# First-chunk denominators kept whole, two weight loads cut in eight, later normalization, and dense pieces spread evenly over each pair

## Chip, cores and metric

One Trainium2 chip, eight cores. Each core computes one of the eight sequences of the batch with the same program; the cores exchange nothing. The metric is the device time in microseconds of the slowest core.

## Reference

For each sequence (2048 tokens, width 1024), with 16 heads of 64:

```python
xn = layernorm(x)                                   # no affine part
q, k, v = split(xn @ w_qkv)                         # per head, 64 wide
q, k = rotate(q), rotate(k)                         # in half of the heads
scores = q k^T / 8 + bias                           # causal; half of the heads add -|i-j|/256
s = softmax(scores) v  @ w_o
gate = softmax(xn @ gate_w.T)                       # 8 experts
lora = sum_e gate_e * lora_V_e (lora_U_e xn)        # rank 16 each
g = silu(xn @ weight.T + lora / 16)
y = x + s * g
```

## The kernel before

Tokens are cut into four **chunks** of 512 queries (c = 0 to 3) and heads into eight **pairs** (p). A **step** s = (c, p, t) handles one tile of 128 keys for one pair: scores, exponential, mask on the diagonal, product with V, and row sums ("denominators", a matmul with ones). A pair has 4c+4 steps, so there are 32, 64, 96 and 128 steps in the chunks, 320 in all.

TensorE takes two steps at a time, a **double step**: scores of the next two steps (s+2 and s+3), then a number of **pieces** of dense work, then the V products of s and s+1, then their denominators. A piece is one 128x512 product over 128 rows in four quarters of columns. Pieces make up **units**: q, k, v projections of 8 pieces, f (feed-forward) of 9, o and w (output projection) of 8 and 6, and g (gate and lora U) of 2 short ones. During a chunk the projections of the next one are made; in the last chunk f, g, o, w. Units use two PSUM banks (psF) in turn, so unit n waits until unit n-2 has been evicted by VectorE.

How many pieces have been made by step s stands in the table PIECES_BY, and UNITS_BY counts the units finished by it. **VectorE** walks over the steps in order: at step s the statistics of an x tile if s is in NORM_AT (L769 to L780), then evictions of the units up to UNITS_BY[s] (L811 to L819 with rotation, L821, L826, L840 and others), then normalizing of that x tile (at s-1 in NORM_AT, L790), then the ends of gates and sigmoids by FINISH_AT, then `normalize` of the pair before (L904) and, at the last step of a pair, `unload` (L891), which copies the V product out of PSUM. **ScalarE** walks over the same steps: exponential of step s (L718), at t = 1 the logarithm of the last pair's denominators (L702), then their inverse (L706), the inverse deviation of an x tile (L649, L652), the gate's exponential (L667), the sigmoids' tanh (L677). **SyncE** issues the DMAs in the order of the steps: transposes of normalized x (L1062), the spreading of the inverse denominators (L1074), transposes of the gate product tg (L1100), loads and stores. **GpSimd** masks the diagonal tiles (L1036) and issues the weight loads.

The denominators of a pair are summed packed into 256 columns: four row groups of 32 hold the two heads for the first and for the second 256 queries (L596). To multiply them with the 128x512 product they are spread: `spread_inverse` issues six DMAs from dn to oc, and `normalize` waits for all six. Only the last pair of all sums them directly, on 64 rows of 512 columns for each head (L584). For the last pair of the third chunk and seven of the fourth, VectorE takes the inverse (L893, L898).

The buffer dn is one, and so is oc: the logarithm of a pair waits for the `normalize` of the pair before it.

Of the kernel before, what the change touches and what calls it, by code (L numbers as in the profile page):

```python
# [12 lines left out]
D = 1024  # L13
# [158 lines left out]
FIRST_UNITS = 8  # L172
STEP0 = (0, 32, 96, 192)
NSTEP = 320
PAIR_PIECES = (40, 24, 25, 69)
FIRST = (10, 6, 6, 10)
NORM_AT = {1: 4, 3: 5, 5: 6, 7: 7, 14: 8, 18: 9, 22: 10, 26: 11, 36: 12, 44: 13, 52: 14, 60: 15}


# [1 line left out]
    return STEP0[c] + p * (4 * c + 4) + t  # L181


def pieces_in_pair(c, t):

    left = PAIR_PIECES[c] - FIRST[c]
    return FIRST[c] + left * t // (4 * c + 3)


STEPS = [(c, p, t) for c in range(NC) for p in range(NPAIR) for t in range(4 * c + 4)]  # L190
PIECES_BY = []
for c_, p_, t_ in STEPS:
    PIECES_BY.append(PROLOGUE + sum(NPAIR * PAIR_PIECES[k] for k in range(c_))
                     + p_ * PAIR_PIECES[c_] + pieces_in_pair(c_, t_))
PIECES_BY[-2:] = [UNIT_END[-1]] * 2
PIECES_BY[-4:-2] = [UNIT_END[-3]] * 2
UNITS_BY = [sum(e <= b for e in UNIT_END) for b in PIECES_BY]
NUNIT = len(UNIT_END)
UNITS = list(all_units())
# [2 lines left out]
def side_tables():  # L202

    ops = []
    finish = {}
    for n in range(FIRST_UNITS, NUNIT):
        first = sum(b <= n for b in UNITS_BY)
        if UNITS[n][0] == "f":
            ops += [(n, first + 2)]
        elif UNITS[n][0] == "g":  # L210
            finish[n] = first + 2
        elif UNITS[n][0] in ("q", "k") and pair_is_rope(UNITS[n][2]):
            finish[n] = first + 3
# [21 lines left out]


INV_AT = (1, 2)
LAST_PAIR = 8 * NC - 1
SPREAD = ((0, 0, 0, 32), (0, 32, 0, 64), (0, 96, 32, 32), (1, 0, 64, 32), (1, 32, 64, 64), (1, 96, 96, 32))


# [2 lines left out]
    return 2 if c else 1  # L244


def normalize_t(c):

    return 6 if c else 3


def diag_before(c, p, t):
# [9 lines left out]
def build():  # L262
# [173 lines left out]
    def tensor_program(tensor):  # L436
# [14 lines left out]
        def filler():  # L451
            for n, (kind, i, k) in enumerate(all_units()):
                out = psF[:, 512 * (n % 2):512 * (n % 2) + 512]
                if n >= 2:
                    tensor.wait_ge(v_fill, n - 1)
                if kind in ("q", "k"):
                    if n == 0:
                        tensor.wait_ge(a_xt, 4)
                    elif (kind, k) == ("q", 0):
                        for tile in range(4 * i, 4 * i + 4):  # L460
                            tensor.wait_ge(d_tr[tile], 16)
                    if i == 0 and k % 2 == 0:
                        tensor.wait_ge(d_wqk[2 * (k // 2) + (kind == "k")], 16)
                    for dt2 in range(DT):
                        lo = (k // 2) * 4096 + (2048 if kind == "k" else 0) + dt2 * 256 + 128 * (k % 2)
                        mm = quarters(out, wqk[:, lo:lo + 128],
                                    xnT[:, i * 4096 + dt2 * 512:i * 4096 + dt2 * 512 + 512],
                                    dt2 == 0, dt2 == DT - 1)
                        if dt2 == DT - 1:
                            mm.then_inc(pe_fill, 1)  # L470
                        yield
                elif kind == "v":
                    if i == 0:
                        tensor.wait_ge(d_wv[k], 16)
                    for dt2 in range(DT):
                        lo = 4096 * k + dt2 * 512
                        mm = quarters(out, xn_lhs(i, dt2), wv[:, lo:lo + 512],
                                    dt2 == 0, dt2 == DT - 1)
                        if dt2 == DT - 1:
                            mm.then_inc(pe_fill, 1)  # L480
                        yield
                elif kind == "g":
                    if i == 0:
                        tensor.wait_ge(d_wgu, 16)
                    for dt2 in range(DT):
                        mm = quarters(out[:, 0:GU], xn_lhs(i, dt2),
                                    wgu[:, dt2 * GU:dt2 * GU + GU],
                                    dt2 == 0, dt2 == DT - 1)
                        if dt2 == DT - 1:
                            mm.then_inc(pe_fill, 1)  # L490
                        if dt2 % 4 == 3:
                            yield
                elif kind == "f":
                    if i == 0:
                        tensor.wait_ge(d_wff, 16)
                    for dt2 in range(DT):
                        lo = dt2 * D + 512 * k
                        quarters(out, xn_lhs(i, dt2), wff[:, lo:lo + 512], dt2 == 0, False)
                        yield
                    if i == 0:  # L500
                        tensor.wait_ge(v_wvl, 1)
                    tensor.wait_ge(d_tg[i % 2], 16 * (i // 2 + 1))
                    quarters(out, tgT[:, (i % 2) * ER:(i % 2) * ER + ER],
                           wvl[:, 512 * k:512 * k + 512], False, True).then_inc(pe_fill, 1)
                    yield
                else:
                    if i == 0:
                        tensor.wait_ge(d_wo, 16)
                    pairs = range(NPAIR - 2) if kind == "w" else range(NPAIR)
                    tensor.wait_ge(v_norm, NPAIR * (i // 4) + pairs[-1] + 1)  # L510
                    for p in pairs:
                        q = (i // 4) * 4096 + p * 512 + (i % 4) * 128
# [57 lines left out]
        def denominators(s):  # L570
# [3 lines left out]
            if t == 0 and s > 0:  # L574
                if reciprocal_on_dve(m - 1):
                    tensor.wait_ge(v_oc, oc_count(m - 1) + 1)
                else:
                    tensor.wait_ge(a_den, m)
            if m == LAST_PAIR:
                home = psS if s >= NSTEP - 2 else psO  # L580
                for k in range(2):
                    lo = 1024 * (s % NP) + 512 * k
# [50 lines left out]
    def scalar_program(scalar):  # L633
# [64 lines left out]
        def log_den(m):  # L698
            scalar.wait_ge(pe_av, step_of(m // NPAIR, m % NPAIR, 4 * (m // NPAIR) + 3) + 1)
            if m >= 1:  # L700
                scalar.wait_ge(v_norm, m)
            scalar.activation(dn[:], psO[:, 512:768], AF.Ln, bias=0.0, scale=1.0).then_inc(a_den, 1)  # L702

        def inverse_den(m):
            scalar.wait_ge(a_den, m + 1)
            scalar.activation(dn[:], dn[:], AF.Exp, bias=0.0, scale=-1.0).then_inc(a_rec, 1)  # L706

        side = sigmoids()
        handled = 0
# [31 lines left out]
    def vector_program(vector):  # L741
# [216 lines left out]
        for s, (c, p, t) in enumerate(STEPS):  # L958
# [17 lines left out]
            if t == normalize_t(c) and s > 3:  # L976
# [25 lines left out]
    def gpsimd_program(gpsimd):  # L1002
# [26 lines left out]
        loaded = 0  # L1029
        for s, (c, p, t) in enumerate(STEPS):  # L1030
            if t >= 4 * c:
                pre = 128 * t - 512 * c
# [6 lines left out]
            if loaded == 0 and UNITS_BY[s] > LAST_LOW:  # L1039
                loaded = 1  # L1040
                gpsimd.wait_ge(pe_fill, LAST_LOW + 1)
                gpsimd.dma_start(wff, w_ffT).then_inc(d_wff, 16)
            if loaded == 1 and UNITS_BY[s] > LAST_HIGH:
                loaded = 2
                gpsimd.wait_ge(pe_fill, LAST_HIGH + 1)
                gpsimd.dma_start(wo, w_o).then_inc(d_wo, 16)
# [7 lines left out]
    def sync_program(sync):  # L1054
# [108 lines left out]
```

## Time and profile before

| | us |
|---|---|
| median of 3 runs | 643.42 |
| lowest, highest | 642.22, 691.9 |
| the profiled execution | 643.8 |
| its span on the slowest core (core 4) | 642.0 |
| spans of the cores | 628.9 to 642.0 |
| TensorE busy | 542.4 (84%) |
| VectorE busy | 323.1 (50%) |
| ScalarE busy | 319.6 (50%) |

The difference of 1.8 us between the profiled execution and its span lies around the program. A stretch of the trace is named by its start and end in us from the span's start. [...] The granted clock is 1.00 at 2.4 GHz and 0.50 at 1.2 GHz; a value between is a mean over the stretch.

### The profile page before, as it was taken

What the parts mean: (1) busy time and instruction counts of PE and PEld (TensorE: products, weight loads), DVE (VectorE), ACT (ScalarE), POOL (GpSimd) and SP (SyncE); (2) the same over time, 40 slices, a digit from 0 to 9 for tenths busy, and PEclk for the clock granted to TensorE, in tenths of its full rate; (3) what the DMA queues carried; (4) which work ended last, traced back from release to release, by engine and by line L of the source; (5) the groups of instructions that cost most, each with busy time, mean ns of one, the idle gap of its engine ahead of it and who ended that gap; (6) DMA issues with size and microseconds to landing.
All of it is one profiled execution on the core that took longest, in us unless ns stands there. A gap on an engine that the chain in (4) does not pass through costs nothing.

```text
span 642.0 us, 22990 instructions; the slowest of 8 cores (628.9 to 642.0 us)
## 1 busy us (share of the span) xinstructions
PE 542.4 (84%) x9188; PEld 247.0 (38%) x9188; DVE 323.1 (50%) x641; ACT 319.6 (50%) x460; POOL 70.5 (11%) x152
## 2 busy tenths in 40 slices
PE   1888694684499999999998799999999999988693
PEld 0433242231244444444443344444444444443241
DVE  6548564363237653343443124564655646464357
ACT  2122130122047676777776577655756656565350
POOL 2111010000001121011111000001010010000004
PEclk9998897976889999999999899999999999999888
DMA  8999322303212211011715401223232262220003
GB/s 199 173 216 218 87 75 68 67 1 84 71 30 52 53 35 51 19 27 27 134 34 83 82 23 36 87 79 101 66 102 86 74 225 77 86 70 6 19 3 131
DMA packets 38378, 50.66 MB, mean 79 GB/s; under 512 B 19698, under 2 KB 27762, under 8 KB 37764
## 3 DMA queue, kind: packets, MB, share of 16 engines
q1 hardware_dynamic: 35360, 36.98, 20.6%
q0 software_dynamic: 2016, 11.03, 10.4%
q8 instruction: 75, 1.23, 0.8%
q10 hardware_dynamic: 900, 1.21, 0.6%
q14 instruction: 27, 0.22, 0.1%
HBM read 40.03 MB, written 8.39 MB: 75 GB/s over the span
## 4 chain that ended last, share of the span: by engine, by line
PE 66%; DVE 10%; issue 8%; DMA 6%; SPq 5%; ACT 3%; DVEq 1%; ACTq 0%
PE psF L448 38%; PE psS L539 11%; PE psO L565 8%; PE psS L545 4%; DMA oc<-dn 4%; PE psO L596 4%; SPq L1074 3%; ACT P L718 3%; DVE rot L811 1%; DVE VA L790 1%; SPq L1062 1%; DMA tgT<-tg 1%; DMA QO<-x 1%; DVE wv L840 1%; DVE QO L904 1%
## 5 line engine op out<-in xcount | busy, mean ns | idle before, releaser
L718 ACT ACTIVATE P<-psS 128x1024 bf16<-128x1024 f32 (+1 forms) x320 | 271.4, 892 | 122.7 <-PE psS L545 62.1
L448 PE MATMUL psF<-xnT,wqk 128*32 128x512 bf16 x1536 | 130.7, 396 | 24.2 <-DVE QO L812 8.9
L449 PE MATMUL psF<-xnT,wqk 128*32 128x512 bf16 x512 | 130.2, 396 | 0.0
L539 PE MATMUL psS<-QO,KT 64*128 64x512 bf16 (+3 forms) x640 | 105.4, 357 | 15.2 <-ACT P L718 14.7
L1036 POOL TENSOR_SCALAR_AFFINE_SELECT P<-P 128x256 bf16<-128x256 bf16 x128 | 55.2, 442 | 535.1 <-ACT P L718 535.0
L565 PE MATMUL psO<-P,VA 128*32 128x512 bf16 (+3 forms) x1272 | 89.2, 357 | 0.6 <-DVE oc L891 0.6
L448 PE MATMUL psF<-wv,xnT 128*32 128x512 bf16 x768 | 65.5, 395 | 22.2 <-DVE VA L826 12.1
L448 PEld LDWEIGHTS psF<-xnT,wqk 128*32 128x32 bf16 x1536 | 49.3, 99 | 89.6 <-issue 52.7
L448 PE MATMUL psF<-wqk,xnT 128*32 128x512 bf16 x768 | 66.0, 383 | 7.1 <-DVE wv L840 4.6
L449 PE MATMUL psF<-wqk,xnT 128*32 128x512 bf16 x256 | 65.6, 384 | 0.0
L449 PE MATMUL psF<-wv,xnT 128*32 128x512 bf16 x256 | 65.2, 395 | 0.0
L448 PE MATMUL psF<-wqk,QO 128*32 128x512 bf16 x732 | 61.3, 388 | 0.9 <-DVE QO L912 0.6
L449 PE MATMUL psF<-wqk,QO 128*32 128x512 bf16 x244 | 61.1, 388 | 0.0
L596 PE MATMUL psO<-P,ones 128*32 128x256 bf16 (+1 forms) x1092 | 59.4, 272 | 0.3 <-issue 0.3
L539 PEld LDWEIGHTS psS<-QO,KT 64*128 64x128 bf16 x640 | 28.7, 94 | 68.6 <-issue 62.2
L545 PE MATMUL psS<-ramp,onex 64*128 64x512 bf16 (+3 forms) x320 | 55.1, 350 | 0.0
L904 DVE TENSOR_TENSOR QO<-oc 128x512 bf16<-128x512 f32 x31 | 22.6, 728 | 63.7 <-DMA oc<-dn 63.6
L565 PEld LDWEIGHTS psO<-P,VA 128*32 128x32 bf16 x1272 | 35.6, 99 | 36.1 <-issue 5.0
L702 ACT ACTIVATE dn<-psO 128x256 f32<-128x256 f32 x23 | 8.9, 386 | 80.5 <-DVE QO L904 79.7
L811 DVE TENSOR_TENSOR rot<-psF,trig 128x512 bf16<-128x512 f32 x32 | 22.1, 690 | 52.2 <-PE psF L449 52.1
L826 DVE CAST VA<-psF 128x512 bf16<-128x512 f32 x32 | 22.0, 689 | 50.3 <-PE psF L449 50.3
L448 PEld LDWEIGHTS psF<-wv,xnT 128*32 128x32 bf16 x768 | 24.5, 99 | 55.4 <-issue 35.6
(109 smaller groups left out, 641.7 us busy)
## 6 DMA issues: line engine op xcount, KB each, us to landing
wv<-x SPq DMA_DIRECT2D x12, 512.0 KB, 3.6
y<-wv SPq DMA_DIRECT2D x24, 256.0 KB, 2.2
QO<-x SPq DMA_DIRECT2D x8, 512.0 KB, 6.1
KT<-x SPq DMA_DIRECT2D x8, 512.0 KB, 7.4
wqk<-w_qk POOLq DMA_DIRECT2D x8, 512.0 KB, 21.3
oc<-dn SPq DMA_DIRECT2D x124, 32.0 KB, 1.9
oc<-dn SPq DMA_DIRECT2D x62, 64.0 KB, 2.3
wv<-w_v POOLq DMA_DIRECT2D x2, 1024.0 KB, 23.2
```

The source lines that it names most:

```text
L448: tensor.matmul(out[lo:lo + 32, :], weights[:, lo:lo + 32], moving, start=start, stop=stop)
L449: return tensor.matmul(out[96:128, :], weights[:, 96:128], moving, start=start, stop=stop)
L539: mm = tensor.matmul(psS[:, lo + pre:lo + 512], KT[rows, kt:kt + 128], QO[rows, q + pre:q + 512], start=True, stop=not decay)
L545: mm = tensor.matmul(psS[:, lo + pre:lo + 512], onex[rows, 128 * (p // 2):128 * (p // 2) + 128], ramp[rows, x + pre:x + 512], start=False, ...
L565: tensor.matmul(home[64 * k + e:64 * k + e + 32, pre:512], v_weights(t, p, k)[:, e:e + 32], P[:, lo + pre:lo + 512], start=(t == 0 or s == ...
L596: mm = tensor.matmul(psO[rows, 512 + skip:768], ones64[:, 0:32], P[:, lo + skip:lo + 256], start=t == 0, stop=t == 4 * c + 2 * h + 1)
L718: scalar.activation(dst[:, :, pre:512], src[:, :, pre:512], AF.Exp, bias=-M0, scale=0.125).then_inc(a_exp, 1)
L811: vector.tensor_tensor(u, src, trig[:, CW:2 * CW], ALU.mult).then_inc(v_u, 1)
L826: vector.tensor_copy(VA[:, lo:lo + 512], src).then_inc(v_fill, 1)
L904: vector.tensor_tensor(QO[:, lo:lo + 512], oc[:, 0:512], oc[:, 512:1024], ALU.mult).then_inc(v_norm, 1)
L1036: gpsimd.affine_select(blk, blk, pattern=[[0, 2], [1, 128]], base=0, channel_multiplier=-1, compare_op=ALU.is_ge, fill=0.0).then_inc(p_mas ...
L1074: sync.dma_start(oc[to:to + rows, 512 + 256 * h:768 + 256 * h], dn[at:at + rows, :]).then_inc(d_den, 16)
```

## The change

Five edits.

1. `direct_den(m)` is true for the eight pairs of the first chunk and for the last pair. For these TensorE sums the denominators directly on 512 columns, ScalarE takes logarithm and inverse in oc itself, no DMA spreads them, and `normalize` waits for ScalarE.
2. PIECES_BY is made by `level_pieces`: within a pair each double step gets so many pieces that its matmul passes (dense, scores, V products, denominators) come out even, with at least 3. Both steps of a double step now have the same entry. In the third chunk the pairs without decay get 28 pieces and those with decay 22, in place of 25 each. From the third chunk on an entry is moved to the end of a g unit if one is within 4 pieces.
3. The gate's end comes one step later (`first + 3`).
4. `normalize` of the pair before comes at t = 7 (second chunk, 4 for its first pair), 9 (third) and 8 (fourth), in place of 6.
5. The loads of w_ff and w_o are issued in eight parts each, one at every odd step, in place of one DMA each.

The pieces of each double step, before and after, for a pair without and one with decay (before, both are alike):

```
chunk 0  before 20 20                    after 20 20              / 19 21
chunk 1  before 8 5 5 6                  after 6 6 7 5            / 4 5 7 8
chunk 2  before 7 4 3 4 3 4              after 4 5 4 5 6 4        / 3 3 3 3 5 5
chunk 3  before 13 8 8 8 8 8 8 8         after (pair 6) 7 10 8 9 9 8 12 6 / (pair 5) 4 8 7 8 9 7 11 11
last pair before 13 8 8 8 8 8 4 12       after 7 8 7 8 7 8 12 12
```

```diff
-PAIR_PIECES = (40, 24, 25, 69)
-FIRST = (10, 6, 6, 10)
+PAIR_PIECES = ((40, 40), (24, 24), (28, 22), (69, 69))
+LEAST = 3
-def pieces_in_pair(c, t):
-    left = PAIR_PIECES[c] - FIRST[c]
-    return FIRST[c] + left * t // (4 * c + 3)
+def direct_den(m):
+    return m < NPAIR or m == LAST_PAIR
+def score_passes(s):
+    if s >= NSTEP:
+        return 0.0
+    c, p, t = STEPS[s]
+    return (512 - max(0, 128 * t - 512 * c)) / 512 * (2 if pair_is_decay(p) else 1)
+def value_passes(s):
+    c, p, t = STEPS[s]
+    pre = max(0, 128 * t - 512 * c)
+    den = (512 - pre) / 512 if direct_den(NPAIR * c + p) else min(256, 512 - pre) / 512
+    return (512 - pre) / 512 + den
+def level_pieces(s0, n, total):
+    work = [score_passes(s + 2) + score_passes(s + 3) + value_passes(s) + value_passes(s + 1)
+            for s in range(s0, s0 + n, 2)]
...
+    ends = [int(round(x)) for x in np.cumsum([max(LEAST, lo - w) for w in work])]
+for c_ in range(NC):
+    for p_ in range(NPAIR):
+        for end_ in level_pieces(step_of(c_, p_, 0), 4 * c_ + 4, PAIR_PIECES[c_][p_ % 2]):
+            PIECES_BY += [base_ + end_] * 2
+        base_ += PAIR_PIECES[c_][p_ % 2]
+GATE_ENDS = [e for e, u in zip(UNIT_END, all_units()) if u[0] == "g"]
+for s_ in range(STEP0[2], NSTEP - 8, 2):
+    near_ = min(GATE_ENDS, key=lambda e: abs(e - PIECES_BY[s_]))
+    if abs(near_ - PIECES_BY[s_]) <= 4 and near_ - PIECES_BY[s_ - 1] >= LEAST:
+        PIECES_BY[s_] = PIECES_BY[s_ + 1] = near_
@@ side_tables
-            finish[n] = first + 2
+            finish[n] = first + 3
@@ normalize_t
-    return 6 if c else 3
+    if c == 0:
+        return 3
+    return (4 if p == 0 else 7, 9, 8)[c - 1]
@@ tensor_program
-                        tensor.wait_ge(d_wff, 16)
+                        tensor.wait_ge(d_wff, 16 * DT)
-                        tensor.wait_ge(d_wo, 16)
+                        tensor.wait_ge(d_wo, 16 * DT)
-            if m == LAST_PAIR:
+            if direct_den(m):
@@ scalar_program: log_den, inverse_den
-            scalar.activation(dn[:], psO[:, 512:768], AF.Ln, ...).then_inc(a_den, 1)
+            if direct_den(m):
+                scalar.activation(oc[:, 512:1024], psO[:, 512:1024], AF.Ln, ...).then_inc(a_den, 1)
+            else:
+                scalar.activation(dn[:], psO[:, 512:768], AF.Ln, ...).then_inc(a_den, 1)
-            scalar.activation(dn[:], dn[:], AF.Exp, bias=0.0, scale=-1.0).then_inc(a_rec, 1)
+            den = oc[:, 512:1024] if direct_den(m) else dn[:]
+            scalar.activation(den, den, AF.Exp, bias=0.0, scale=-1.0).then_inc(a_rec, 1)
@@ vector_program: normalize
-            vector.wait_ge(d_den, 96 * (m + 1))
+            if direct_den(m):
+                vector.wait_ge(a_rec, m + 1)
+            else:
+                vector.wait_ge(d_den, 96 * (m - NPAIR + 1))
@@ gpsimd_program
-                gpsimd.dma_start(wff, w_ffT).then_inc(d_wff, 16)
+            if s % 2 and ff_parts < DT and UNITS_BY[s] > LAST_LOW:
+                if ff_parts == 0:
+                    gpsimd.wait_ge(pe_fill, LAST_LOW + 1)
+                lo = D * ff_parts
+                gpsimd.dma_start(wff[:, lo:lo + D], w_ffT[:, lo:lo + D]).then_inc(d_wff, 16)
+                ff_parts += 1
+            elif s % 2 and o_parts < DT and UNITS_BY[s] > LAST_HIGH:
... (w_o in the same way)
@@ sync_program
-            if t == inverse_t(c) + 1 and s > 3:
+            if t == inverse_t(c) + 1 and s > 3 and not direct_den(NPAIR * c + p - 1):
```

## Rows read from the trace of the kernel before

**Rows 1.** The page: span, TensorE, and its granted clock in forty slices.

```profile
span 642.0 us, 22990 instructions; the slowest of 8 cores (628.9 to 642.0 us)
PE 542.4 (84%) x9188; PEld 247.0 (38%) x9188; DVE 323.1 (50%) x641; ACT 319.6 (50%) x460; POOL 70.5 (11%) x152
PEclk9998897976889999999999899999999999999888
```

**Rows 2.** Sums over stretches, the first row naming the columns.

```profile
core 4: us, PE busy (x) PEld busy (x) DVE busy (x) ACT busy (x) POOL busy (x), PEclk, DMA share, GB/s
390.64:586.30 195.66, 184.64 (x3444) 86.57 (x3441) 108.51 (x222) 118.85 (x155) 12.41 (x29) 1.00 0.28 90
38.40:67.95 29.55, 24.36 (x401) 11.55 (x401) 21.61 (x48) 6.84 (x18) 3.45 (x9) 0.94 0.98 203
67.95:178.96 111.01, 70.86 (x1104) 32.00 (x1104) 51.64 (x106) 19.61 (x43) 8.93 (x23) 0.81 0.27 63
81.44:97.95 16.51, 16.34 (x298) 7.95 (x296) 11.92 (x26) 4.95 (x10) 2.60 (x6) 0.99 0.23 65
178.96:268.17 89.21, 88.08 (x1499) 40.27 (x1498) 48.81 (x95) 57.90 (x88) 14.46 (x32) 0.99 0.18 41
281.42:296.37 14.95, 14.95 (x244) 6.36 (x240) 5.43 (x10) 10.93 (x14) 2.31 (x6) 1.00 0.09 21
325.18:338.74 13.56, 13.05 (x222) 5.74 (x218) 6.76 (x15) 10.82 (x14) 2.07 (x6) 1.00 0.09 22
338.74:356.86 18.12, 15.54 (x267) 6.67 (x265) 5.13 (x15) 11.17 (x15) 2.42 (x6) 1.00 0.63 104
356.86:375.68 18.82, 14.64 (x219) 5.87 (x218) 4.49 (x7) 10.93 (x14) 1.28 (x4) 0.91 0.25 46
586.30:624.40 38.10, 32.11 (x475) 13.22 (x476) 17.39 (x32) 18.24 (x23) 1.57 (x4) 0.91 0.04 10
```

**Rows 3.** Who waited for whom between 36 and 180 us: total, times, longest.

```profile
ACT dn L702 <- DVE QO L904: 69.4, 6, 15.3
DVE QO L904 <- DMA oc<-dn: 37.5, 5, 9.2
```

**Rows 4.** Timeline from 96 to 112 us, VectorE, SyncE's queue and TensorE.

```profile
99.72 0.81 DVE L790 TENSOR_SCALAR VA<-QO,mvv 128x1024 bf16<-128x1024 f32 x1
...
102.59 3.71 SPq L1074 DMA_DIRECT2D oc<-dn  x6
...
107.67 0.69 DVE L904 TENSOR_TENSOR QO<-oc 128x512 bf16<-128x512 f32 x1 [7.15 <-DMA oc<-dn]
...
109.91 0.61 PE L448 MATMUL psF<-xnT,wqk 128*32 128x512 bf16 x3 [8.32 <-DVE QO L821]
```

**Rows 5.** Timeline from 49 to 55 us, VectorE and TensorE.

```profile
50.01 0.69 DVE L773 BATCH_NORM_STATS2 stats<-QO 128x6 f32<-128x512 f32 x1
...
51.89 0.69 DVE L821 CAST KT<-psF 128x512 bf16<-128x512 f32 x1
...
54.59 0.68 DVE L891 COPY oc<-psO 128x512 f32<-128x512 f32 x1
...
53.73 0.23 PE L539 MATMUL psS<-QO,KT 64*128 64x128 bf16 x2 [2.53 <-ACT P L718]
```

**Rows 6.** DMAs issued between 340 and 365 us, KB each, us to landing.

```profile
wqk<-w_o POOLq DMA_DIRECT2D x1, 2048.0 KB, 16.8
oc<-dn SPq DMA_DIRECT2D x4, 32.0 KB, 10.8
```

**Rows 7.** Who waited for whom between 391 and 624 us.

```profile
ACT gu L667 <- DVE gu L835: 22.9, 15, 2.7
ACT rot L677 <- DVE QO L883: 15.5, 3, 7.0
...
PE psF L448 <- DMA tgT<-tg: 5.0, 3, 2.5
...
PE psF L448 <- DVE wv L840: 4.6, 8, 0.8
```

More of the change, by code:

```diff
@@ L181, in step_of @@
     return STEP0[c] + p * (4 * c + 4) + t
-def pieces_in_pair(c, t):
-    left = PAIR_PIECES[c] - FIRST[c]
-    return FIRST[c] + left * t // (4 * c + 3)
 STEPS = [(c, p, t) for c in range(NC) for p in range(NPAIR) for t in range(4 * c + 4)]
-PIECES_BY = []
-for c_, p_, t_ in STEPS:
-    PIECES_BY.append(PROLOGUE + sum(NPAIR * PAIR_PIECES[k] for k in range(c_))
-                     + p_ * PAIR_PIECES[c_] + pieces_in_pair(c_, t_))
+LAST_PAIR = 8 * NC - 1
+def direct_den(m):
[13 more added lines that the diff above has]
+            for s in range(s0, s0 + n, 2)]
+    lo, hi = 0.0, 200.0
+    for _ in range(60):
+        level = (lo + hi) / 2
+        if sum(max(LEAST, level - w) for w in work) > total:
+            hi = level
+        else:
+            lo = level
+    ends = [int(round(x)) for x in np.cumsum([max(LEAST, lo - w) for w in work])]
+    ends[-1] = total
+    return ends
+PIECES_BY = []
+base_ = PROLOGUE
+for c_ in range(NC):
[3 more added lines that the diff above has]
+        base_ += PAIR_PIECES[c_][p_ % 2]
 PIECES_BY[-2:] = [UNIT_END[-1]] * 2
 PIECES_BY[-4:-2] = [UNIT_END[-3]] * 2
+GATE_ENDS = [e for e, u in zip(UNIT_END, all_units()) if u[0] == "g"]
[3 more added lines that the diff above has]
+        PIECES_BY[s_] = PIECES_BY[s_ + 1] = near_
 UNITS_BY = [sum(e <= b for e in UNIT_END) for b in PIECES_BY]
@@ L237 @@
 INV_AT = (1, 2)
-LAST_PAIR = 8 * NC - 1
 SPREAD = ((0, 0, 0, 32), (0, 32, 0, 64), (0, 96, 32, 32), (1, 0, 64, 32), (1, 32, 64, 64), (1, 96, 96, 32))
@@ L244, in inverse_t, with normalize_t @@
     return 2 if c else 1
-def normalize_t(c):
-    return 6 if c else 3
+def normalize_t(c, p):
+    if c == 0:
+        return 3
+    return (4 if p == 0 else 7, 9, 8)[c - 1]
 def diag_before(c, p, t):
@@ L701, in log_den @@
                 scalar.wait_ge(v_norm, m)
-            scalar.activation(dn[:], psO[:, 512:768], AF.Ln, bias=0.0, scale=1.0).then_inc(a_den, 1)
+            if direct_den(m):
+                scalar.activation(oc[:, 512:1024], psO[:, 512:1024], AF.Ln, bias=0.0, scale=1.0).then_inc(a_den, 1)
+            else:
+                scalar.activation(dn[:], psO[:, 512:768], AF.Ln, bias=0.0, scale=1.0).then_inc(a_den, 1)
         def inverse_den(m):
             scalar.wait_ge(a_den, m + 1)
-            scalar.activation(dn[:], dn[:], AF.Exp, bias=0.0, scale=-1.0).then_inc(a_rec, 1)
+            den = oc[:, 512:1024] if direct_den(m) else dn[:]
+            scalar.activation(den, den, AF.Exp, bias=0.0, scale=-1.0).then_inc(a_rec, 1)
         side = sigmoids()
@@ L902, in normalize @@
             vector.wait_ge(v_oc, oc_count(m))
-            vector.wait_ge(d_den, 96 * (m + 1))
+            if direct_den(m):
+                vector.wait_ge(a_rec, m + 1)
+            else:
+                vector.wait_ge(d_den, 96 * (m - NPAIR + 1))
             vector.tensor_tensor(QO[:, lo:lo + 512], oc[:, 0:512], oc[:, 512:1024],
@@ L975, in vector_program @@
                 reciprocals(NPAIR * c + p - 1, INV_AT.index(t))
-            if t == normalize_t(c) and s > 3:
+            if t == normalize_t(c, p) and s > 3:
                 normalize(NPAIR * c + p - 1)
@@ L1027, in gpsimd_program @@
         gpsimd.dma_start(wvl[:], w_vlT).then_inc(d_wvl, 16)
-        loaded = 0
+        ff_parts = o_parts = 0
         for s, (c, p, t) in enumerate(STEPS):
@@ L1038, in gpsimd_program @@
                                      fill=0.0).then_inc(p_mask, 1)
-            if loaded == 0 and UNITS_BY[s] > LAST_LOW:
-                loaded = 1
-                gpsimd.wait_ge(pe_fill, LAST_LOW + 1)
-                gpsimd.dma_start(wff, w_ffT).then_inc(d_wff, 16)
[L1043 to L1046, printed above, removed]
+            if s % 2 and ff_parts < DT and UNITS_BY[s] > LAST_LOW:
[5 more added lines that the diff above has]
+            elif s % 2 and o_parts < DT and UNITS_BY[s] > LAST_HIGH:
+                if o_parts == 0:
+                    gpsimd.wait_ge(pe_fill, LAST_HIGH + 1)
+                lo = D * o_parts
+                gpsimd.dma_start(wo[:, lo:lo + D], w_o[:, lo:lo + D]).then_inc(d_wo, 16)
+                o_parts += 1
         for i, k in FINAL_POOL:
```

## Prediction

> **What bounds the kernel now.** I read the page first: TensorE is busy 84% of a span of 642.0 us, VectorE and ScalarE half of it, and the slices of the granted clock dip to 7 and 6 of ten between 80 and 176 us [rows 1]. So TensorE sets the pace, and about 100 us of idle time is the prize. Then the sums over stretches say where it lies. From 178.96 to 268.17 us, the second chunk, TensorE is busy 88.08 of 89.21 us at clock 0.99: nothing to win. From 67.95 to 178.96, most of the first chunk, it is busy 70.86 of 111.01 us at a mean clock of 0.81, between its two levels of 1.2 and 2.4 GHz [rows 2]. Then the waits of the first chunk: VectorE stands 37.5 us before L904 until the DMAs into oc land, up to 9.2 us at a time, and ScalarE 69.4 us for L904 [rows 3]. The timeline of one such case shows the chain: VectorE ends the x tile at 100.5, SyncE issues the six spreading DMAs from 102.59 to 106.30, L904 starts at 107.67 after 7.15 us of waiting, the eviction queued behind it comes next, and TensorE, whose psF bank was not free, starts again at 109.91 after 8.32 us [rows 4]. An engine that is half idle stops the one that is the bound, since its queue holds the evictions behind a transfer.
>
> **First chunk, stalls removed.** Between 67.95 and 178.96 lie eleven double steps (of steps 8 to 28). Three of them, 81.44 to 97.95, had no stall: 16.51 us, so 5.50 each, at clock 0.99 [rows 2]. With no DMA before L904 all eleven go at this pace: 60.5 us. Direct denominators add 0.75 of a pass of 512 columns per pair (2.5 in place of 1.75). A piece is such a pass, and a double step of 5.50 us holds 20 of them and some 4.5 passes of the rest, so a pass is 0.22 us and the eleven double steps gain 0.9 us. 111.0 - 61.4 = **49.6 us less**. Each ScalarE instruction on denominators becomes twice as wide, a few tenths of a us on an engine that is busy 19.61 of 111.01 us: nothing. What is next late is VectorE: 11.92 busy of the 16.51 us of the undisturbed stretch, 72%, and I walked its queue through steps 14 to 28 with these instruction times and found it at most some tenths of a us late. Bounds: 41 (two of the steps' worth of VectorE queueing per pair) to 50.
>
> **First chunk, first four double steps.** Here the new table costs something. x tiles 4 to 7 have their statistics at odd steps 1, 3, 5, 7. Before, the pieces were spread over both steps of a double step, so the statistics at 50.01 ran between evictions. Now every unit of a double step belongs to its even step, so statistics of an odd step queue behind all its evictions and the normalizing of the tile before. ScalarE's inverse deviation waits for the statistics and stands ahead of the next exponential, and that one holds up the scores: the wait was 2.53 us already at 53.73 [rows 5]. After the last unit of a double step VectorE now does a rotation or a copy (both together 51.89 to 54.59, 2.7 us [rows 5]; the rotation 2.1), the normalizing (0.81 [rows 4]) and the statistics (50.01 to 51.9). With 0.5 us for the two small ScalarE instructions, up to 0.8 for the exponential and 0.2 for the semaphores, that is some 6 us from the end of the unit. TensorE has about 1 us of its own work to put beside it, and the last unit ends up to 1 us before the double step does. Three waits of about 4.7 us, 14.2 us together, stand against 3.8 us now: 10.4 more. After such waits the array runs at the lower level for a while (clock 0.94 over this stretch, 0.81 over the stalled one [rows 2]), which I take as 1.5 us in two more cases. **13.5 us more**; bounds 6 (the waits overlap the evictions better than I walked) and 17.
>
> **First chunk's end and second chunk.** The stretch 178.96 to 268.17 still holds one slow first double step and 1.1 us of idle time [rows 2]. With `normalize` at the last step and no eight-piece double step after a unit boundary, **2 less** (0 to 3).
>
> **Third chunk, loads.** The pairs from 338.74 to 375.68 take 18.12 + 18.82 = 36.94 us. One pair of each kind that nothing disturbed, 281.42 to 296.37 and 325.18 to 338.74, takes 14.95 + 13.56 = 28.51 [rows 2]. The extra 8.4 us have two causes that the change touches. The w_o load takes 16.8 us, and the spreading DMAs issued beside it 10.8 [rows 6], where 1.4 lay between the last issue and L904 in the first chunk [rows 4], so L904 at t = 6 waits and evictions behind it too; and the gate unit in mid double step makes ScalarE wait. An eighth of the load is 16.8/8 = 2.1 us, one every double step of 2.3 to 2.5 us (a sixth of the undisturbed pairs), and L904 now comes six steps (some 7 us) after the spreading is issued. GpSimd's queue gains fourteen issues between masks, at SyncE's price 3.71/6 = 0.62 us each [rows 4]; a mask is wanted only after the next scores and at least three pieces, 5 passes or 1.1 us, which hides one. **8.4 less**, bounds 5 and 9. The Trainium skill has a rule that speaks against this edit (DMA: Bandwidth & Descriptors, "Queues, rings and completion order"): each DMA engine takes turns between queue rows packet by packet. By it SyncE's transfers would never stand behind the whole load, cutting it in eight would change nothing, and the stalls would stay. The rows speak for standing behind it [rows 6].
>
> **Third chunk, levelling.** A pair without decay is limited by ScalarE (10.82 of 13.56 us busy, and a handover before each exponential), one with decay by TensorE (14.95 of 14.95) [rows 2]. Moving three pieces over gives 4 x 3 x 0.22 = 2.6 us of TensorE work to where it may have room. But the count of passes leaves out ScalarE's logarithm and inverse in the first double steps, which seven pieces cover now and three or four won't: about 0.4 us a pair, 3.2 us. **1 less**; bounds 3 more, 3 less.
>
> **Fourth chunk, seven pairs.** From 390.64 to 586.30 TensorE is idle 195.66 - 184.64 = 11.0 us [rows 2]. Its waits are short and all hang on a gate unit: it needs the bank of the f unit before (8 times, 4.6 us), it waits for the transposed tg (5.0 us with the last pair), and ScalarE stands 22.9 us for the gate's maximum ahead of exponentials [rows 7]. With the gate unit at the end of a double step, V products, denominators and scores (over a us) lie between it and the next f unit, and a step later ScalarE finds the maximum ready. I leave 2 us, since the first gate, whose product is needed two double steps later, now ends a step later. **9 less** (4 to 11.5). The even table itself brings nothing here: no double step with eight pieces is near ScalarE's pace.
>
> **Last pair.** 586.30 to 624.40 takes 38.10 us, 6.0 idle, at clock 0.91 [rows 2]. One cause is the transposed tg, the other ScalarE standing up to 7.0 us for the end of a sigmoid [rows 7], which VectorE does behind an eviction of the following double step; with both steps alike in the table the sigmoid's end no longer falls behind it. Against it, the last two double steps hold 12 pieces each. **5 less** (1 to 7).
>
> **Sum.** -49.6 + 13.5 - 2 - 8.4 - 1 - 9 - 5 = -61.5. Against the profiled execution's own 643.8 us (0.4 over the median) this gives **582**. All bad ends, -41 + 17 - 0 - 5 + 3 - 4 - 1 = -31, give 613; all good ends 566. They won't fall together, and I cut the upper one to 605 and let the lower one reach 564. A difference of 2%, some 13 us, is what can be told from no change; the least of these gains is over twice that.
>
> **Rivals.**
> *The statistics cost nothing, or the clock does not fall for them*: TensorE's waits there stay near today's 3.8 us. For it: the eviction times are means, and small shifts decide whether the exponential waits. Then 13.5 becomes about 2, and the time is 571. Chance 0.12, inside the range.
> *VectorE becomes the bound of the first chunk*: it is at 72% of the undisturbed stretch, and with everything of a double step queued at its even step each heavy one could hold a bank up by 1.5 us. Eleven double steps give 16 more: 598. Against it: two light steps follow each heavy one. Chance 0.12.
> *The loads in eight parts still hold up the spreading*, as by the packet rule, or because parts come back to back: the 8.4 are not won, and twice 3 us come on top since both loads now overlap two pairs' spreading: 597. Chance 0.06; the later `normalize` speaks against it.
> *The clock yields*: today the array rests in a third of the first chunk on all cores; without rests all eight run dense from 38 to 560 us. If the granted clock then fell to 0.81, the mean of the stalled stretch [rows 2], about 490 dense us would become 600, and the time 690, slower than now. It decides from a clock of about 0.88, where 490/0.88 takes back the 61.5 and 5 more. Against it: 0.99 over the 89.21 us of the second chunk, with all cores as dense [rows 2]. Chance 0.02. The Trainium skill (TensorE: Matmul & The Clock Gate, "Seeing it yourself") states such a cap, 13/16 of the full clock once three cores of a die run dense matmuls; the dense stretches of this trace don't agree with it.
> *The direct denominators don't reach the wait*, because L904 stays late for another reason, such as ScalarE's inverse behind a blocked logarithm: then the 49.6 fail and the statistics still cost 13.5, the other terms give 25.4, and the time is 643.8 - 11.9 = 632, within 2%. Chance 0.02: ScalarE's 69.4 us of waiting for L904 [rows 3] end with the DMA before that L904.
> The forecast itself has 0.66. Faster by over 2%: 0.96; within 2%: 0.02; slower: 0.02.
>
> **What would show it.** No wait of L904 for a DMA before 180 us, and double steps of 5.5 us from step 8 on. Waits of TensorE for ScalarE of 4 to 5 us in the first three double steps, with VectorE's statistics ending just before. The step from first to second chunk near 144 us instead of 179. Pairs of 13.6 and 14.5 us throughout the third chunk, and spreading DMAs that land within 5 us. No wait of 0.6 us after a gate unit in the fourth, and its first seven pairs within 187 us. A clock of 0.98 or more in the dense stretches. The prediction is wrong if VectorE's queue, not TensorE, sets the first chunk, or if the clock gives way.

## The result, and the profile after

| | us |
|---|---|
| before, beside it | 642.22 median (641.61 to 643.42) |
| after | 611.55 median (610.15 to 612.38) |
| ratio | 0.952, 95% interval 0.949 to 0.955 |
| forecast | 582, range 564 to 605 |

Faster by 5%, about half of what was forecast, and outside the range. In some executions of eight of the fourteen kernels of this document, cores of one die or of both are granted a lower mean clock (down to 0.80) and the time is up to 12% longer; these are left out of every median, range and ratio given here. The span fell from 642.0 to 609.5 us, 32.5 us against 61.5. The rows below are sums over stretches of the kernel after (columns as in [rows 2]), cut at the same events as the stretches of before: start of the dense pieces of double steps 0, 8 and 30, start of the third chunk's pieces, of the fourth chunk's and the last pair's scores, and of the last twelve pieces.

```profile
core 6: us, PE busy (x) PEld busy (x) DVE busy (x) ACT busy (x) POOL busy (x), PEclk, DMA share, GB/s
38.60:83.28 44.68, 27.85 (x409) 12.15 (x409) 24.00 (x52) 7.66 (x19) 3.27 (x9) 0.84 0.74 138
83.28:149.14 65.86, 63.16 (x1122) 29.94 (x1120) 49.53 (x102) 21.47 (x42) 8.85 (x23) 0.98 0.35 74
149.14:250.49 101.35, 88.94 (x1498) 40.17 (x1497) 48.54 (x94) 57.63 (x88) 13.06 (x32) 1.00 0.15 36
250.49:370.88 120.39, 115.24 (x1858) 49.10 (x1857) 40.50 (x81) 87.24 (x113) 22.35 (x48) 0.99 0.35 55
370.88:562.60 191.72, 184.96 (x3482) 86.66 (x3478) 109.44 (x225) 117.81 (x154) 11.65 (x28) 1.00 0.30 91
562.60:591.35 28.75, 28.16 (x443) 11.77 (x441) 17.02 (x31) 18.59 (x24) 1.58 (x4) 1.00 0.05 13
591.35:609.50 18.15, 7.28 (x132) 3.23 (x128) 12.99 (x19) 1.64 (x4) 6.46 (x5) 0.87 0.33 117
```

| stretch | before | after | difference | forecast |
|---|---|---|---|---|
| first four double steps | 29.55 | 44.68 | +15.1 | +13.5 |
| the next eleven | 111.01 | 65.86 | -45.2 | -49.6 |
| end of first, and second chunk | 89.21 | 101.35 | **+12.1** | **-2** |
| third chunk | 122.47 | 120.39 | -2.1 | -9.4 |
| fourth, seven pairs | 195.66 | 191.72 | -3.9 | -9 |
| last pair | 38.10 | 28.75 | -9.4 | -5 |
| tail | 17.60 | 18.15 | +0.6 | 0 |

The first chunk went much as foreseen, gain and loss. The second, where I saw "nothing to win", lost 12 us where 2 had been forecast as a gain; that is 14 of the 29 us missed.

**The first chunk's loss.** Timeline after, 48 to 60 us, VectorE, ScalarE and TensorE:

```profile
53.28 0.43 DVE L866 TENSOR_TENSOR QO<-QO,rot 128x512 bf16<-128x512 bf16 x1
53.63 0.81 DVE L837 TENSOR_SCALAR VA<-QO,mvv 128x1024 bf16<-128x1024 f32 x1
54.35 0.69 DVE L820 BATCH_NORM_STATS2 stats<-QO 128x6 f32<-128x512 f32 x1
...
56.36 0.20 ACT L692 ACTIVATE mvv<-mvv 128x1 f32<-128x1 f32 x1 [9.26 <-DVE mvv L827]
...
58.06 0.29 PE L582 MATMUL psS<-QO,KT 64*128 64x128 bf16 x2 [6.06 <-ACT P L765]
```

Rotation, normalizing, statistics, ScalarE's deviation, exponential, scores: one behind the other. The statistics that started at 50.01 [rows 5] start at 54.35, and TensorE waits 6.06 us, not 2.53. There are four such waits up to 83 us, of 1.7, 6.1, 4.3 and 4.8 us; before, the four were 1.3, 2.5, 0.4 and 0.9.

**The second chunk's loss.** Timeline after, 160 to 186 us, at two places:

```profile
170.59 0.69 DVE L858 TENSOR_TENSOR rot<-psF,trig 128x512 bf16<-128x512 f32 x1 [3.52 <-PE psF L492]
...
172.69 0.69 DVE L820 BATCH_NORM_STATS2 stats<-QO 128x6 f32<-128x512 f32 x1
...
174.71 0.20 ACT L692 ACTIVATE mvv<-mvv 128x1 f32<-128x1 f32 x1 [3.85 <-DVE mvv L827]
...
175.89 0.67 PE L582 MATMUL psS<-QO,KT 64*128 64x512 bf16 x4 [1.97 <-ACT P L765]
...
178.59 0.69 DVE L858 TENSOR_TENSOR rot<-psF,trig 128x512 bf16<-128x512 f32 x1 [2.46 <-PE psF L492]
...
180.69 0.69 DVE L954 TENSOR_TENSOR QO<-oc 128x512 bf16<-128x512 f32 x1
181.48 0.69 DVE L938 COPY oc<-psO 128x512 f32<-128x512 f32 x1
...
181.47 0.39 ACT L748 ACTIVATE dn<-psO 128x256 f32<-128x256 f32 x1 [3.10 <-DVE QO L954]
...
182.32 0.40 PE L608 MATMUL psO<-P,VA 128*32 128x512 bf16 x4 [1.65 <-DVE oc L938]
```

At the first place the statistics (step 44) stand behind a rotation that the table moved from the double step of t = 0 to that of t = 2: these hold four and five pieces where eight and five were. At the second, a rotation at the pair's very end stands ahead of `normalize` (L954) and `unload` (L938), so ScalarE waits 3.10 us to read the denominators and TensorE 1.65 us to write V products. Over the whole stretch TensorE waits 8.3 us for ScalarE and 3.8 us for `unload`, 12.1 of the 12.4 us in which it is not busy (101.35 - 88.94); before, it was idle for 1.1 us.

**The third chunk's loads.** GpSimd's queue after, 284 to 345 us, then the DMAs issued between 322 and 345 us (KB each, us to landing):

```profile
291.70 0.55 POOL L1093 DMA_DIRECT2D wqk<-w_ffT  x1 [11.83 <-ACT P L765]
...
294.49 2.68 POOL L1093 DMA_DIRECT2D wqk<-w_ffT  x5
...
326.39 2.68 POOL L1099 DMA_DIRECT2D wqk<-w_o  x5 [2.91 <-PE psF L492]
```

```profile
wqk<-w_o POOLq DMA_DIRECT2D x8, 256.0 KB, 7.0
oc<-dn SPq DMA_DIRECT2D x4, 32.0 KB, 5.7
```

The parts don't come one every double step. Where no mask holds GpSimd, five leave in 2.68 us. Still, the spreading lands in 5.7 us, not 10.8 [rows 6] (both are medians of the 32 KB DMAs; the last of the six lands after 6.8 us, before after 11.8).

### The profile page after: what moved, and what is told of

It is laid out like the page before. It is cut to its first block, busy times and chain, and to the rows that moved or that the text cites. A ratio compares the mean times of both kernels' runs of the same rounds, so it can differ in the third digit from the quotient of the medians.

```text
span 609.5 us, 23012 instructions; the slowest of 8 cores (605.3 to 609.5 us)
## 1 busy us (share of the span) xinstructions
PE 536.2 (88%) x9220; PEld 244.3 (40%) x9220; DVE 323.2 (53%) x641; ACT 321.2 (53%) x460; POOL 75.7 (12%) x166
## 4 chain that ended last, share of the span: by engine, by line
PE 68%; DVE 9%; issue 8%; DMA 7%; ACT 5%; SPq 1%; DVEq 1%; ACTq 0%; POOLq 0%
PE psF L491 41%; PE psS L582 11%; PE psO L608 8%; ACT P L765 4%; PE psS L588 4%; PE psO L639 4%; DMA wv<-w_v 3%; DMA tgT<-tg 2%; DVE rot L858 2%; DMA KT<-x 1%; DVE QO L954 1%; PE psO L627 1%; DVE rot L863 1%; PE psF L492 1%; DVE stats L820 1%
## 5 line engine op out<-in xcount | busy, mean ns | idle before, releaser
L582 PE MATMUL psS<-QO,KT 64*128 64x512 bf16 (+3 forms) x640 | 104.1, 351 | 32.5 <-ACT P L765 32.0
L1086 POOL TENSOR_SCALAR_AFFINE_SELECT P<-P 128x256 bf16<-128x256 bf16 x128 | 52.9, 425 | 495.4 <-ACT P L765 495.3
L608 PE MATMUL psO<-P,VA 128*32 128x512 bf16 (+3 forms) x1272 | 87.5, 350 | 7.2 <-DVE oc L938 6.8
L491 PEld LDWEIGHTS psF<-xnT,wqk 128*32 128x32 bf16 x1536 | 49.6, 99 | 69.1 <-issue 33.2
L491 PE MATMUL psF<-wv,xnT 128*32 128x512 bf16 x768 | 62.5, 383 | 3.2 <-DMA wv<-w_v 2.1
L491 PE MATMUL psF<-wqk,xnT 128*32 128x512 bf16 x768 | 64.5, 380 | 0.6 <-DVE wv L887 0.6
L492 PE MATMUL psF<-wqk,xnT 128*32 128x512 bf16 x256 | 64.1, 381 | 0.0
L492 PE MATMUL psF<-wv,xnT 128*32 128x512 bf16 x256 | 62.3, 383 | 0.0
L491 PE MATMUL psF<-wqk,QO 128*32 128x512 bf16 x732 | 60.1, 380 | 0.9 <-DVE QO L962 0.6
L492 PE MATMUL psF<-wqk,QO 128*32 128x512 bf16 x244 | 59.8, 380 | 0.0
L639 PE MATMUL psO<-P,ones 128*32 128x256 bf16 (+1 forms) x996 | 52.6, 269 | 0.0
L608 PEld LDWEIGHTS psO<-P,VA 128*32 128x32 bf16 x1272 | 34.8, 97 | 42.1 <-issue 13.9
L492 PEld LDWEIGHTS psF<-xnT,wqk 128*32 128x32 bf16 x512 | 45.2, 100 | 0.1
L491 PEld LDWEIGHTS psF<-wv,xnT 128*32 128x32 bf16 x768 | 24.3, 97 | 34.7 <-issue 14.2
L639 PEld LDWEIGHTS psO<-P,ones 128*32 128x32 bf16 x996 | 28.6, 97 | 21.5 <-issue 0.5
```

The lines of the kernel that those rows point to most:

```text
L491: tensor.matmul(out[lo:lo + 32, :], weights[:, lo:lo + 32], moving, start=start, stop=stop)
L492: return tensor.matmul(out[96:128, :], weights[:, 96:128], moving, start=start, stop=stop)
L582: mm = tensor.matmul(psS[:, lo + pre:lo + 512], KT[rows, kt:kt + 128], QO[rows, q + pre:q + 512], start=True, stop=not decay)
L608: tensor.matmul(home[64 * k + e:64 * k + e + 32, pre:512], v_weights(t, p, k)[:, e:e + 32], P[:, lo + pre:lo + 512], start=(t == 0 or s == ...
L639: mm = tensor.matmul(psO[rows, 512 + skip:768], ones64[:, 0:32], P[:, lo + skip:lo + 256], start=t == 0, stop=t == 4 * c + 2 * h + 1)
```

## Experiments

The first column is the median time of each kernel's executions. The others are stretches of the profiled execution, each the median of the eight cores; chunks are cut here at their first exponential, which is half a us or so from the cuts above, and the start and the last 19 to 21 us are left out. The profile rows below are of the slowest core, where a stretch can be some us longer than the median: a short fall of the granted clock on that core is often what makes it the slowest. "before" had 642.3 beside e1 to e4, 645.4 beside e5 to e8, and an unusually long 653.5 beside e9 to e12, so those four are compared with each other.

| | us | 1st chunk | 2nd | 3rd | 4th, 7 pairs | last pair |
|---|---|---|---|---|---|---|
| before | 642.2 | 140.5 | 89.0 | 120.6 | 196.6 | 35.2 |
| after | 611.6 | 112.4 | 101.3 | 120.0 | 191.8 | 24.0 |
| e1 direct denominators alone | 597.5 | 96.5 | 88.7 | 120.4 | 196.4 | 35.1 |
| e2 after, even statistics | 594.3 | 93.8 | 103.0 | 120.7 | 192.2 | 24.0 |
| e3 after, normalize at 6 | 612.8 | 112.3 | 101.3 | 121.0 | 191.8 | 24.0 |
| e4 after, old table | 597.4 | 97.5 | 92.5 | 118.0 | 195.5 | 33.9 |
| e5 e2, old table in 2nd chunk | 584.8 | 93.9 | 92.7 | 120.1 | 191.3 | 24.0 |
| e6 e2, normalize at 5 | 588.9 | 93.8 | 97.3 | 119.7 | 191.3 | 24.0 |
| e7 after, one DMA per load | 615.6 | 112.5 | 101.3 | 122.4 | 191.2 | 24.0 |
| e8 before, loads in parts | 639.4 | 141.1 | 88.6 | 117.7 | 196.7 | 33.9 |
| e9 combined | 576.2 | 93.8 | 88.9 | 116.0 | 191.3 | 24.0 |
| e10 e9, few gate ends | 579.1 | 94.6 | 88.9 | 116.0 | 197.1 | 24.0 |
| e11 e9, gate at first + 2 | 599.2 | 94.0 | 88.9 | 117.5 | 214.0 | 24.0 |
| e12 e9, normalize at 6 | 578.6 | 93.8 | 88.9 | 115.9 | 194.5 | 24.0 |

**e1.** The kernel before with edit 1 of the change and no other.

> The kernel before with the direct denominators of the first chunk alone (edit 1). Theory A (queue order: the new table puts VectorE's statistics, normalize and unload behind all evictions of a double step, and this eats half of the gain): the eleven double steps from 8 to 28 fall from 111 us to 61 to 66, nothing is added in the first four (29.5 us) or in the second chunk (89.2 us), so 593 to 600 us, faster than the whole change. Rival B (the whole change's other edits are worth what they add): the direct denominators alone give less than the whole change, 612 to 620 us.

Measured: ratio 0.930 (0.926 to 0.935), 45 us less than before and 14 less than the whole change. The first and second chunk of e1:

```profile
35.59:134.32 98.73, 88.99 (x1540) 42.01 (x1539) 73.88 (x155) 31.29 (x62) 12.82 (x32) 0.97 0.57 117
134.32:223.03 88.71, 87.16 (x1506) 40.10 (x1504) 48.72 (x95) 58.55 (x89) 14.47 (x32) 1.00 0.16 39
```

One edit of five is worth more than all five: the other four together cost 14 us. Theory A holds, rival B falls.

**e2.**

```diff
-NORM_AT = {1: 4, 3: 5, 5: 6, 7: 7, 14: 8, ...}
+NORM_AT = {2: 4, 4: 5, 6: 6, 8: 7, 14: 8, ...}
```

> The whole change with the statistics of x tiles 4 to 7 at steps 2, 4, 6, 8 in place of 1, 3, 5, 7, so that they stand ahead of the evictions of their double step. Theory A: TensorE's waits for ScalarE in the first three double steps (1.7, 6.1, 4.3, 4.8 us) vanish with their slow clock, 10 to 14 us less than the whole change, 598 to 601 us. Rival B (VectorE simply has too much work there, whatever the order): the waits move to psF banks and at most 3 us go, 609 us.

Measured: ratio 0.924 (0.921 to 0.928), 17 us less than after, more than the 10 to 14 of theory A. First chunk and second of e2:

```profile
37.06:130.84 93.78, 85.43 (x1537) 41.06 (x1535) 73.98 (x155) 31.55 (x62) 12.62 (x32) 1.00 0.62 126
130.84:236.60 105.76, 93.82 (x1501) 41.40 (x1500) 48.53 (x94) 57.63 (x88) 13.01 (x32) 0.95 0.14 32
```

VectorE does the same 74 us of work as in e1 in a shorter chunk, at full clock: its order was the trouble, not its load, and rival B falls. TensorE's waits for ScalarE at the beginning of the chunk fall from 18.4 us (after, 36 to 91 us) to 1.5 us (37 to 80 us). The 105.76 us of the second chunk belong to this core, with clock 0.95; six of the eight cores take 102.9 or 103.0 at 0.98.

**e3.**

```diff
-    return (4 if p == 0 else 7, 9, 8)[c - 1]
+    return (4 if p == 0 else 6, 9, 8)[c - 1]
```

> The whole change with normalize back at t = 6 in the second chunk (pairs after the first). Theory A (in the second chunk the table is the cause, the late normalize adds its own 0.6 us ahead of unload): 3 to 5 us less than the whole change. Rival C (the late normalize alone holds up unload and the logarithm, and is all of the 12 us that the second chunk grew by): 10 to 12 us less.

Measured: 612.8 (609.6 to 615.3), ratio 0.953 (0.948 to 0.958), no gain, and the second chunk at 101.3 as in after; the 3 to 5 us of theory A and the 12 of rival C both failed. I had overlooked that with an even table all evictions of a double step stand at its even step: t = 6 and t = 7 lie behind the same rotation. So this run says nothing of the late normalize; e5, e6 and e9 do.

**e4.** After, with the table and `pieces_in_pair` of before, 25 pieces in each pair of the third chunk, and the gate's end at first + 2, which by my reading of the queues that table needs; first + 3 with it was not run.

> The whole change with the table of pieces of before (25 pieces in every pair of the third chunk, entries for each step) and the gate's end at first + 2, which that table needs; direct denominators, load parts and later normalize stay. Theory A: first four double steps back at 29 to 30 us (15 less than the whole change), second chunk back near 90 us (8 to 12 less), the fourth chunk and the last pair lose what the even table gave (8 to 12 more): 592 to 600 us. Rival C (the late normalize made the second chunk longer): second chunk stays at 100 us, 603 us or more.

Measured: ratio 0.930 (0.926 to 0.933), 597.4 us as theory A expected. The first chunk is back at 97.5, the second at 92.5, so rival C falls as the cause of most of it; the fourth and the last pair lose 3.7 and 9.9. The even table, with the moved entries and the later gate, gives some 12 us at the end of the kernel (2 us of those 13.6 go into a longer tail) and takes 26 at its beginning and middle (14.9, 8.8 and 2.0).

**e5.** e2 with the old table in the second chunk alone.

> The whole change, statistics of tiles 4 to 7 at even steps as in e2, and the table of before in the second chunk alone. Theory A (in the second chunk the even table puts rotations of a double step ahead of unload, of the statistics and so of ScalarE's exponentials): that chunk takes 90 to 93 us instead of 105.8 in e2 and the total is 579 to 584 us. Rival C (the late normalize is the cause there, which the first three-part comparison could not separate, since with an even table t = 6 and t = 7 lie behind the same evictions): 100 us or more for the chunk, 590 us or more.

Measured: ratio 0.906 (0.903 to 0.909), 584.8, just above what A expected. The second chunk takes 92.7 where e2 has 103.0, so the table was 10.3 us of it; 4.0 over e1 remain. Rival C falls as the whole cause.

**e6.** e2 with this edit:

```diff
-    return (4 if p == 0 else 7, 9, 8)[c - 1]
+    return (4 if p == 0 else 5, 9, 8)[c - 1]
```

> As e2, with normalize at t = 5 in the second chunk, ahead of the last double step's evictions; even table kept. Theory A: what stands before unload is now a rotation of 2.1 us alone, ScalarE's logarithm no longer waits for normalize; 3 to 6 us less than e2 (588 to 591 us). Rival C (late normalize is the whole cause): the second chunk falls to 91 us, total 580 us. A loss would mean that the spreading DMAs land after t = 5.

Measured: ratio 0.912 (0.909 to 0.915), 588.9, 5.4 less than e2 as theory A expected: with `normalize` ahead of the last evictions the second chunk falls from 103.0 to 97.3, not to 91. Rival C falls.

**e7** and **e8**: after with w_ff and w_o in one DMA each, and before with the parts alone.

> The whole change with w_ff and w_o loaded by one DMA each. The prediction held that the parts and the later normalize win 8.4 us in the third chunk. Theory A (the later normalize alone covers the landing, and GpSimd issues five parts in one burst anyway): within 2 us of the whole change, third chunk 119 to 123 us. Rival D (the parts matter): the pair after the w_o load takes 19 us instead of 14.4, third chunk 4 to 5 us longer, 616 us.

> The kernel before with the loads in eight parts alone. Theory A (parts go out in bursts of five and normalize stays at t = 6): pairs 5 and 6 of the third chunk, 17.9 and 19.0 us, lose at most 2 us together: 640 to 643 us. Rival D (parts alone remove the stall): pair 6 falls to 14 us, 636 to 638 us.

Measured: e7 0.954 (0.950 to 0.957), 615.6 us; on its slowest core the third chunk takes 125.4 where after has 120.9, and its pair p = 6 19.1 against 14.4. e8 0.992 (0.989 to 0.996), within 2% of before; that pair takes 15.0 against 19.0 on the slowest core and 13.8 on the other seven. DMAs of e7 between 328 and 345 us, beside the w_o load:

```profile
wqk<-w_o POOLq DMA_DIRECT2D x1, 2048.0 KB, 17.2
oc<-dn SPq DMA_DIRECT2D x4, 32.0 KB, 11.1
```

In e7 theory A fell and rival D came true. In e8 rival D's mechanism came true (the stall of p = 6 goes), but its total of 636 to 638 did not: 639.4 lies nearer to A's 640 to 643. So cutting the loads takes away the stall, worth 4 to 5 us on the cores that have it, also with the late normalize and although the parts leave in bursts. The cores differ: in e7 the single load lands after 13.9 to 14.5 us on cores 0, 3, 4 and 6, the last spreading DMA beside it after 8.8 to 9.1, and p = 6 takes 14.4 to 14.8, undisturbed; on cores 1, 2, 5 and 7 it is 16.3 to 17.2, 11.1 to 12.0 and 18.0 to 19.1. The time is that of the slowest core, so it has the whole stall. But p = 5 keeps 16.6 to 18.2 us in all these kernels, against 14.7 for an undisturbed pair with decay.

**e9.** After with even statistics, the old table in the second and third chunk, `normalize` at t = 6 in the second, and entries moved to a gate's end in the fourth chunk alone.

> All that the runs so far point to: the whole change with statistics of tiles 4 to 7 at even steps, the table of before (25 pieces each) in the second and third chunk, normalize back at t = 6 in the second; the even table with its gate ends stays in the first and fourth. Theory A, adding up stages: second chunk 89 us as in e1 (94 in e5), third 118 as in e4 (119 in e5), the rest as in e5: 576 to 580 us. If the late normalize in the second chunk costs nothing, or stages don't add up, 583 us or more.

Measured: 576.15 us (575.8 to 576.7), 35 us or 6% less than after, within what theory A expected. The ratio to the before beside it, 0.880 (0.873 to 0.887), is flattered by that long before; against 642.2 it would be 0.897. Second, third and fourth chunk:

```profile
133.52:222.43 88.91, 87.37 (x1508) 40.25 (x1507) 48.73 (x95) 58.52 (x88) 14.47 (x32) 1.00 0.17 38
222.43:338.39 115.96, 112.75 (x1862) 49.15 (x1860) 40.87 (x81) 87.36 (x114) 22.57 (x48) 1.00 0.32 58
338.39:529.66 191.27, 186.02 (x3498) 86.94 (x3500) 110.21 (x229) 118.75 (x157) 11.77 (x29) 1.00 0.28 91
```

Stages add up. The second chunk is at 88.9 on every core, so with the old table the late `normalize` was the other 3.6 to 3.8 us of it (92.5 in e4, 92.7 in e5).

**e10.** Entries are moved to a gate's end from step 288 on only: `range(STEP0[3] + 96, ...)`.

> As e9, with entries moved to a gate's end only from step 288 on (three gates in place of all but one), so that ten gate units lie in mid double step again. If the moved entries are what gained in the fourth chunk (0.7 us of bank wait per gate), its seven pairs take 6 to 8 us more, 584 us. If the even table alone did it, within 2 us of e9.

Measured: 579.1, but the executions differ: 578.8, 579.1 and, the profiled one, 584.4. In that one the fourth chunk takes 197.1 (194.9 to 198.2 by core) against 191.3 in e9. TensorE's waits for the bank of the f unit, in e10 from 342 to 543 us and in e9 from 350 to 570 us:

```profile
PE psF L497 <- DVE wv L893: 3.5, 7, 0.6
```

```profile
PE psF L497 <- DVE wv L893: 0.6, 1, 0.6
```

The moved entries take these waits away, and without them the fourth chunk is back where the old table has it (195.5 in e4), so the even table as such shows no gain in those seven pairs. What they are worth in time is less sure: 3 us by two executions, 8 by the profiled one.

**e11.**

```diff
-            finish[n] = first + 3
+            finish[n] = first + 2
```

> As e9, with the gate's end at first + 2 again. If ScalarE's wait for the gate's maximum ahead of an exponential held TensorE up (about 0.4 us a gate), the fourth chunk takes 4 to 6 us more, 583 us. If the step only delays the transposed product, it gets 1 to 2 us faster by the two stalls for tgT.

Measured: 599.2, 23 us more than e9, several times what was expected. Waits of e11 and of e9 between 350 and 570 us:

```profile
PE psS L588 <- ACT P L771: 20.8, 15, 2.0
ACT gu L716 <- DVE gu L888: 37.2, 14, 3.4
```

```profile
PE psS L588 <- ACT P L771: 2.7, 7, 0.5
ACT gu L716 <- DVE gu L888: 26.0, 14, 3.1
```

A gate unit at the end of a double step's pieces has its maximum ready too late for first + 2: ScalarE stands before the exponential of s + 3, and TensorE's scores behind it, up to 2.0 us at each of 15 places. Edit 2 with its moved entries needs edit 3.

**e12.** `normalize` at t = 6 in the third and fourth chunk too.

> As e9, with normalize at t = 6 in the third and fourth chunk too, so only the loads in parts protect it. Theory A: spreading DMAs land 5 to 6 us after issue beside the load parts, so pairs 5 and 6 of the third chunk lose 3 to 4 us, and the fourth chunk, with both steps alike in the table, 0 to 2 more: 581 to 584 us. If the parts alone were enough, no difference.

Measured: 578.6, 2.4 more than e9. The third chunk does not change (115.9), so there the parts alone were enough, and theory A's 3 to 4 us for pairs 5 and 6 fail; the fourth takes 3.2 more. The later `normalize` is worth having only in the fourth.

## Why the prediction was wrong

**Stalls removed: right, 10% too large.** No wait for a DMA is left before L904 up to 180 us. The eleven double steps took 65.9, not 61.4: 2.8 us of waits for a psF bank (1.1, 1.1, 0.4 and 0.2), which I had walked as "some tenths", and 63.2 us busy at clock 0.98.

**First four double steps: right in mechanism and size** (+15.1 for +13.5): the three waits forecast at 14.2 us were 15.1, and e2 shows the cause by removing it. But I took this as a cost of the first chunk alone.

**Second chunk: the step that failed.** I wrote "nothing to win" from its busy share and put down 2 us less. The mechanism of the paragraph before, VectorE's own work behind all evictions of a double step, works there as well: tiles 12 to 15 have their statistics there, `unload` stands at its pairs' ends, and the table takes pieces away from t = 0 and adds them later in the pair. TensorE does a double step there in 2.8 us on average (89.2 us for 32), not 5.5, so a rotation of 2.1 us can hardly hide. Measured: +12.1; 9 to 10 of it is the table (e4 against after, e5 against e2), 3.6 to 3.8 the late normalize (e4 and e5 against e9), which I had counted as a gain. I read the stretch for what could be won, not for what the edit could lose.

**Third chunk, loads: half.** The stall was where I saw it, and one DMA really holds the spreading up: 10.8 us became 5.7, p = 6 went from 19.0 to 14.4, and e7 and e8 agree at 4 to 5 us. But it was the parts that did it: the later normalize, the other half of this step, left the stall in place in e7 and adds nothing beside the parts in e12. By the packet rule of the Trainium skill (DMA: Bandwidth & Descriptors, "Queues, rings and completion order") cutting would have changed nothing; here it did. The other 3 to 4 us, in p = 5, stayed. The moved entry put the last rotation and the gate at the end of the pair before, ahead of `unload`, and TensorE waited 1.78 us for it in after:

```profile
328.95 0.69 DVE L938 COPY oc<-psO 128x512 f32<-128x512 f32 x1
...
329.79 0.61 PE L608 MATMUL psO<-P,VA 128*32 128x512 bf16 x8 [1.78 <-DVE oc L938]
```

That is not all of it, since e9, without moved entries there, still has 16.1 us in p = 5. That the parts come one each double step was wrong.

**Third chunk, levelling:** forecast 1 less within 3 either way. Pairs 0, 2 and 4, with 28 pieces, grew from 14.0, 14.1 and 13.8 to 16.0, 15.2 and 14.4 us; pairs 1 and 3, with 22, fell from 14.7 to 14.2: 2.7 us more over the five on the slowest core. With the old table all five are back, in e4 to within 0.5 us and in e9 in full. The step rested on a pair without decay being limited by ScalarE, but its own row has TensorE busy for 13.05 of 13.56 us [rows 2], so there was no room for three more pieces.

**Fourth chunk:** forecast 9 less, measured 3.9. The waits for the f unit's bank went as foreseen, from 4.6 us in eight to 0.6 in one. Those for tgT did not (2.5 us before, 2.8 after), and those for ScalarE grew from 1.1 to 2.8. **Last pair:** 5 was too little; 9.4 came, with edits 2 and 3, which e4 takes back. Idle time fell from 6.0 to 0.6 us, and the clock rose from 0.91 to 1.00, which the forecast had left out.

**Rivals.** VectorE as the bound was excluded by e2, the clock by 0.98 to 1.00 in every dense stretch after. The cap of the Trainium skill (TensorE: Matmul & The Clock Gate, "Seeing it yourself") did not hold the dense stretches down: in e9, with TensorE busy 92% of the span on core 0, the eight cores were granted 0.992 to 0.997. Its level does appear for a moment: cores 0 to 3 of after were granted a steady 0.81 between 33.5 and 37.8 us, around the first exponential, and 1.00 or 0.50 from then on. The case that came true, queue order in the *second* chunk, I had not listed, and so the range was too narrow.

The first chunk takes 93.8 to 94.0 us on all cores of e2 but 97.0 to 97.6 on the slowest core of e5, e6 and e9, which have the same edits to it. The other cores of these traces tell why: on five cores of e5, seven of e6 and six of e9 it is 93.8 to 94.5 too. On the slowest core of e9 TensorE pauses for 3.68 us before 67.05, and then the clock stands at its lower level:

```profile
68.50:71.90 3.40, 3.40 (x40) 1.53 (x36) 1.65 (x4) 0.54 (x2) 0.77 (x2) 0.50 1.15 257
```

Open: what that pause waits for isn't shown; the profile names no releaser. The causes in p = 5 of the third chunk weren't separated.

## To carry over

When a table decides how far each engine's queue has come, write out for every stage what each in-order queue holds before and after, also where the profile shows no waits: slack that isn't a wait is invisible there, and a stretch with double steps half as long has half as much of it. An edit that evens out the work of one engine can put the queue of another out of order, so run the one edit with the clear mechanism alone first; here it was worth more than the five. Put work that another engine waits for (statistics, unloads) ahead of evictions, and end a short unit where a step ends only if its consumer moves too.

## Not expected of the hardware

Splitting a 2048 KB load into eight DMAs lowered the landing time of small DMAs issued beside it from 10.8 to 5.7 us, though five of the eight were issued within 2.68 us; these landed after 4.2 to 10.3 us, as against 16.8 us for the one. On cores where the one DMA took 14 us instead of 16 to 17, the same kernel (e7) shows no stall. TensorE's granted clock recovered with the idle time: 0.81 and 0.94 in the first chunk's stretches before, 1.00 over all of it in e2, with all eight cores dense.
